# A fused attention and Mamba-2 kernel: output with tokens on the partitions, work moved from VectorE to GpSimd, decays from sums of logs

### What does this kernel compute?

```python
# layer 0, per image
h = group_norm(x, 8 groups); q, k, v = split(h @ qkv_w.T + qkv_b)
x1 = x + softmax(q @ k.T / sqrt(128)) @ v @ proj_w.T + proj_b
# layer 1, per image; tokens t, heads h (4 of 32 channels), state of 64
u = layer_norm(x1) ; z, xBC, dt = split(u @ in_w.T)
dt = softplus(dt + dt_bias); xs, B, C = split(silu(causal_conv4(xBC)))
dA = exp(dt * -exp(A_log))
state = state * dA[t] + dt[t] * xs[t] * B[t]        # scan over t
y = C[t] . state + Dp * xs
y = y * silu(z); y = y * rsqrt(mean(y*y) + eps) * rms_w
out = y @ out_w.T                                    # token x channel
attn = sigmoid(relu(mean_t(out) @ se1_w.T + se1_b) @ se2_w.T + se2_b)
result = x1 + out * attn                             # attn: one number per channel
```

### Which lines change?

The list ORDER is another one throughout. What the steps do changes as follows.

- Out is computed with tokens on the partitions (four matmuls of 128 columns in place of one of 512). ScalarE multiplies in `y_rstd` per tile (four activations) in place of YrT, YrB, y_rows, y_T, y_b and VectorE's o. The sum over tokens is taken by GpSimd (os) and TensorE (Pl).
- The gate is spread over all partitions by the second squeeze matmul (128 columns); VectorE makes `gated` in the place of `x_all`, which is free by then, and the residual is added in the token layout. XR is gone. The last sum is GpSimd's for the images 0 to 2 and VectorE's for the last one. The output leaves in the token layout and `y` no longer waits for the store of the image before.
- xob and h_lo of the images 1 to 3 move from VectorE to GpSimd.
- Cum makes the sums of logs with two matmuls of 16 columns, ScalarE exponentiates them (dec), they ride along in `dA_rows`, and Dec is one matmul of 512 columns.
- gn_stats1 is split: the statistics of the images 1 to 3 (gn_bs) stand between steps of the first image's attention. 14 matmuls that nobody reads (warm) are laid ahead of the first scores.

```diff
--- before.py
+++ after.py
@@ -33,8 +33,8 @@
...
-gn_stats0 kq_mm gn_mm10 vp_mm gn_dev0 gn_mm20 vp_ev gn_ve0 gn_pow0 gn_aff0 kq_ev h_hi0a win_s h_hi1a win_mm h0a h1a
-h_lo0a xob0a h_lo1a gn_stats1 Q0a V0a@1 q_hi0a q_lo0a gn_mm11 v0a xob1a Q1a S0a q_hi1a alog q_lo1a xob0b S1a V1a@1
-max0a gn_dev1 exp0a v1a S2a exp1a T0a@1 gn_mm21 pT0a S3a T1a@1 max1a PV0a pT1a PV1a exp2a T2a@0 inv0a res0a S4a pT2a
...
+gn_stats0 gn_mm10 vp_mm gn_dev0 gn_mm20 warm3 kq_mm gn_ve0 vp_ev gn_pow0 gn_aff0 win_s h_hi0a xob0a h0a h_hi1a h_lo0a
+h1a kq_ev warm11 Q0a h_lo1a V0a@0 q_hi0a gn_bs3 Q1a q_lo0a q_hi1a gn_bs1 S0a v0a V1a@1 q_lo1a v1a gn_bs2 S1a win_mm
+max0a gn_stats1 exp0a gn_mm11 exp1a S2a T0a@1 S3a pT0a T1a@1 max1a PV0a pT1a gn_dev1 PV1a exp2a exp3a T2a@1 alog S4a
+win_ev pT2a gn_mm21 S5a inv0a res0a T3a@0 max2a PV2a pT3a gn_ve1 PV3a exp4a gn_pow1 exp5a xob0b S6a inv1a gn_aff1
...
@@ -276,20 +275,18 @@
         scanned = sb("scanned", [P, 2, P, QUAD])
         stateT = sb("stateT", [P, 2, QUAD, P])
         yo = th[:, 0, :]
-        y_b = th[:, 1, :]
         y = sb("y", [P, TOKENS])
-        o_img, fin = y, y
+
+        o_tok = y[:, :].rearrange("p (i c) -> p i c", i=TILES)
+        o_sum = sb("o_sum", [P, 2, 2, P])
         y2 = xs
         sq = sb("sq", [P, TOKENS])
         dx = sq
         ms = sb("ms", [P, TILES])
         y_rstd = sb("y_rstd", [P, TILES])
-        y_rows = sb("y_rows", [P, 2, P])
-        y_T = sb("y_T", [P, 2, P], F32R)
         pooled = sb("pooled", [P, 2])
-        hdn = sb("hdn", [SE, 1])
-        tha = sb("tha", [P, 1])
-        att = sb("att", [P, 1])
+        hdn = sb("hdn", [P, 1])
+        th_att = sb("th_att", [P, P])
 
...
+
+        def gated(b, n):
+
+            return x_all[:, b * TOKENS + n * HALF:b * TOKENS + (n + 1) * HALF].rearrange("p (i c) -> p i c", i=QUAD)
+
+        def wait_h_lo(eng, b, k):
+
+            wait(eng, h_lo0_ready, 0, k if b == 0 else 2)
+            if b > 0:
+                wait(eng, h_lo_ready, b - 1, k)
...
-                    wait(sp, fin_ready, b, n + 1)
-                    sp.dma_start(out_d[b][:, half_of(n)], fin[:, half_of(n)]).then_inc(out_sent[n].sem, 16)
+                    four = slice(QUAD * n, QUAD * (n + 1))
+                    if b == BATCH - 1:
+                        wait(sp, fin_last, 0, n + 1)
+                    else:
+                        wait(sp, fin_ready, b, n + 1)
+                    sp.dma_start(out[b][:, four, :], res[:, b, four, :]).then_inc(out_sent[n].sem, 16)
...
+                elif kind == "xob" and b > 0:
+                    four = slice(QUAD * n, QUAD * (n + 1))
+                    pool.wait_ge(res_in[b].sem, 16)
+                    pool.wait_ge(vp_ready.sem, 1)
+                    pool.tensor_tensor(res[:, b, four, :], res[:, b, four, :],
+                                       ob_row[:, :].unsqueeze(1).broadcast_to([P, QUAD, P]), ALU.add
+                                       ).then_inc(xob_ready.sem, 1)
+                elif kind == "h_lo" and b > 0:
+                    wait(pool, h_ready, b, n + 1)
+                    wait(pool, h_hi_ready, b, n + 1)
+                    pool.tensor_tensor(h_lo[:, half], h32[:, half], h_hi[:, half].bitcast(F32), ALU.subtract
+                                       ).then_inc(h_lo_ready.sem, 1)
...
+                    wait(pool, o_ready, b - 1, n + 1)
...
+                elif kind == "os":
+
+                    wait(pool, o_ready, b, n + 1)
+                    wait(pool, filled["Pl"], b - 1, n + 1)
+                    pool.tensor_tensor(o_sum[:, n, :, :], o_tok[:, QUAD * n:QUAD * n + 2, :],
+                                       o_tok[:, QUAD * n + 2:QUAD * (n + 1), :], ALU.add).then_inc(o_sum_ready.sem, 1)
+                elif kind == "fin" and b < BATCH - 1:
+                    four = slice(QUAD * n, QUAD * (n + 1))
+                    wait(pool, gated_ready, b, n + 1)
+                    pool.tensor_tensor(res[:, b, four, :], res[:, b, four, :], gated(b, n), ALU.add
+                                       ).then_inc(fin_ready.sem, 1)
...
-                    wait(act, pooled_ready, b - 1, n + 1)
+                    wait(act, bc_ready, b - 1, n + 1)
...
-                    act.activation(dA[:, n, :], la[:, n, :], ACT.Exp, scale=1.0 / A_SCALE).then_inc(dA_ready.sem, 1)
+                    wait(act, dA_rows_step, b - 1, 2 * n + 2)
+                    act.activation(dA[:, n, 0:R], la[:, n, :], ACT.Exp, scale=1.0 / A_SCALE).then_inc(dA_ready.sem, 1)
+                elif kind == "dec":
+
+                    wait(act, dA_rows_step, b - 1, 2 * n + 2)
+                    bank = take(act, b, "Cum", n)
+                    act.activation(dA[:, n, R:2 * R], bank[:, 0:R], ACT.Exp, scale=1.0 / A_SCALE).then_inc(dec_ready.sem, 1)
...
-                    wait(act, dA_T_ready, b, n + 1)
-                    bank = take(act, b, "DAT", n)
...
                     wait(act, yo_ready, b - 1, n + 1)
                     bank = take(act, b, "Dec", n)
-                    act.activation(decay_in[:, half], bank[:, :], ACT.Exp, scale=1.0 / A_SCALE
-                                   ).then_inc(decay_ready.sem, 1)
+                    act.activation(decay_in[:, half], bank[:, :], ACT.Copy).then_inc(decay_ready.sem, 1)
...
-                elif kind == "y_b":
-                    wait(act, pooled_ready, b - 1, n + 1)
-                    bank = take(act, b, "YrB", n)
-                    act.activation(y_b[:, half], bank[:, :], ACT.Copy).then_inc(y_b_ready.sem, 1)
+                elif kind == "o":
+                    wait(act, y_rstd_ready, b, n + 1)
+                    bank = take(act, b, "Out", n)
+                    for c in range(QUAD):
+                        i = QUAD * n + c
+                        last = act.activation(o_tok[:, i, :], bank[:, tile(c)], ACT.Copy, scale=y_rstd[:, i:i + 1])
+                    last.then_inc(o_ready.sem, 1)
...
                     bank = take(act, b, "SeA", 0)
-                    act.activation(hdn[:, :], bank[0:SE, 0:1], ACT.Relu, bias=vec[0:SE, SE1B:SE1B + 1],
-                                   scale=1.0 / TOKENS).then_inc(hdn_ready.sem, 1)
+                    act.activation(hdn[0:SE, :], bank[0:SE, 0:1], ACT.Relu, bias=vec[0:SE, SE1B:SE1B + 1],
+                                   scale=2.0 / TOKENS).then_inc(hdn_ready.sem, 1)
...
 
+                    wait(act, gated_ready, b - 1, 2)
                     bank = take(act, b, "SeB", 0)
-                    act.activation(tha[:, :], bank[:, 0:1], ACT.Tanh, bias=col[:, HALF_SE2B:HALF_SE2B + 1], scale=0.5
-                                   ).then_inc(tha_ready.sem, 1)
+                    act.activation(th_att[:, :], bank[:, 0:P], ACT.Tanh, scale=0.5).then_inc(tha_ready.sem, 1)
...
+            rows = ident[:, 0:4 * R].rearrange("r (s k c h) -> r k s c h", s=2, k=2, c=QUAD)
+            for k in range(2):
+                V.tensor_reduce(row_head[:, k, :], rows[:, k].rearrange("r s c h -> r h s c"), AX.XY, ALU.add)
+                last = V.tensor_reduce(row_chunk[:, k, :], rows[:, k].rearrange("r s c h -> r c s h"), AX.XY, ALU.add)
+            step_done(last)
+            V.tensor_copy(pick_chunk[:, :], row_chunk[:, 0, :])
+            V.tensor_copy(head_sel[:, :, :], row_head[:, 1, :].unsqueeze(2).broadcast_to([P, HEADS, HEADDIM]))
+            V.tensor_copy(head_mask[:, :, 0], row_chunk[:, 1, :])
+            step_done(V.tensor_tensor(head_mask[:, :, 1:P], row_head[:, 0, :].unsqueeze(2).broadcast_to([P, HEADS, P - 1]),
+                                      row_chunk[:, 1, :].unsqueeze(2).broadcast_to([P, HEADS, P - 1]), ALU.add))
...
-                    for b in range(b0, b1):
+                    if n == 0:
                         for k in range(2):
-                            dve.wait_ge(x0_in[k].sem if b == 0 else x_in[b - 1].sem, 16)
-                            ins = V.bn_stats(gn_raw[:, b, k, :], x_all[:, b * TOKENS + k * HALF:
-                                                                      b * TOKENS + (k + 1) * HALF])
-                    step_done(ins)
+                            dve.wait_ge(x0_in[k].sem, 16)
+                            ins = V.bn_stats(gn_raw[:, 0, k, :], x_all[:, half_of(k)])
+                        step_done(ins)
+                    else:
+                        dve.wait_ge(gn_raw_ready.sem, BATCH - 1)
                     for b in range(b0, b1):
                         ins = V.bn_aggr(gn_mv[:, b, :], gn_raw[:, b, :, :])
                     ins.then_inc(gn_stats_done.sem, 1)
+                elif kind == "gn_bs":
+                    dve.wait_ge(x_in[n - 1].sem, 16)
+                    for k in range(2):
+                        ins = V.bn_stats(gn_raw[:, n, k, :], x_all[:, n * TOKENS + k * HALF:n * TOKENS + (k + 1) * HALF])
+                    ins.then_inc(gn_raw_ready.sem, 1)
...
-                if kind == "xob":
+                if kind == "xob" and b == 0:
...
-                                    ).then_inc(xob_ready.sem, 1)
```

(126 more changed lines are left out.)

197 lines of the change are left out of this document (95 added, 102 removed).

### What did one profiled run look like?

The page is one execution under the profiler, slowest core; times in us unless marked ns, Lnnn a source line. Parts: engine busy times, 40 slices in busy tenths (PEclk is TensorE's granted clock), DMA queues, the critical chain, the costliest instruction groups (busy, mean ns, idle before and its releaser), DMA issues.

```text
span 326.9 us, 6452 instructions
## 1 busy us (share of the span) xinstructions
PE 284.5 (87%) x2206; PEld 232.1 (71%) x2206; DVE 261.0 (80%) x586; ACT 187.3 (57%) x347; POOL 81.9 (25%) x99
## 2 busy tenths in 40 slices
PE   0598999999999999899999999999999988756663
PEld 0477897897879778676787877887987765445542
DVE  4674475997798978969989998988999988996523
ACT  1324577978786855666587656566574835641011
POOL 6000100001011025541502522162023176107340
PEclk9999999999999999999999999999999999996777
DMA  7900000000000000000000000000000010000101
GB/s 216 369 6 1 2 0 3 0 2 0 2 1 3 0 2 2 0 3 1 2 1 9 25 34 1 2 0 3 3 0 2 2 64 1 3 0 2 64 0 66
DMA packets 3791, 7.34 MB, mean 22 GB/s; under 512 B 656, under 2 KB 1584, under 8 KB 3760
## 3 DMA queue, kind: packets, MB, share of 16 engines
q1 hardware_dynamic: 3216, 6.72, 5.7%
q10 hardware_dynamic: 544, 0.21, 0.2%
HBM read 4.83 MB, written 2.10 MB: 21 GB/s over the span
## 4 chain that ended last, share of the span: by engine, by line
PE 57%; DVE 26%; issue 7%; ACT 4%; POOL 2%; DMA 2%; DVEq 1%; ACTq 0%; POOLq 0%
PE mamba L947 20%; PE attn_out L947 12%; PE scores L947 12%; PE turn L1015 6%; DVE L L872 4%; DVE pre L822 3%; DVE neg_max L784 3%; PE turn L947 2%; DMA out<-y 2%; DVE gn_raw L707 1%; PE mamba L1073 1%; DVE scanned L892 1%; DVE L L884 1%; DVE y L936 1%; DVE y L907 1%
## 5 line engine op out<-in xcount | busy, mean ns | idle before, releaser
L947 PE MATMUL attn_out<-values,pT 128*128 128x129 f32 x512 | 66.8, 276 | 0.3 <-DVE res L793 0.2
L947 PEld LDWEIGHTS attn_out<-values,pT 128*128 128x128 f32 x512 | 62.9, 191 | 4.2 <-issue 2.8
L533 ACT ACTIVATE probs<-scores,neg_max 128x512 f32<-128x512 f32 x64 | 42.8, 684 | 25.8 <-DVE neg_max L784 20.4
L784 DVE TENSOR_REDUCE neg_max<-scores 128x1 f32<-128x1024 f32 x32 | 39.0, 1218 | 15.5 <-PE scores L947 15.1
L539 ACT ACTIVATE pT<-turn 128x512 f32<-128x512 f32 x64 | 37.4, 594 | 14.4 <-PE turn L1015 8.9
L872 DVE TENSOR_TENSOR_SCAN L<-mamba,ident 128x512 f32<-128x512 f32 x32 | 38.2, 1212 | 2.3 <-PE mamba L947 2.1
L1015 PE MATMUL turn<-ident,probs 128*128 128x128 f32 x256 | 37.8, 273 | 0.0
L822 DVE SCALAR_TENSOR_TENSOR pre<-raw,vec,pre 128x512 f32<-128x512 f32 x48 | 37.5, 789 | 0.2
L947 PE MATMUL scores<-h_hi,q_hi 128*128 128x512 f32 x64 | 31.4, 491 | 3.4 <-ACT probs L533 2.5
L1015 PEld LDWEIGHTS turn<-ident,probs 128*128 128x128 f32 x256 | 30.2, 141 | 5.8 <-issue 3.3
L445 POOL TENSOR_TENSOR ln_rstd<-ln_var,neg_half 128x4 f32<-128x4 f32 x8 | 8.5, 1066 | 81.1 <-DVE ln_var L804 81.1
(11 more groups left out here) (189 smaller groups left out, 572.1 us busy)
## 6 DMA issues: line engine op xcount, KB each, us to landing
res<-in_x_tok SPq DMA_DIRECT2D x4, 512.0 KB, 8.1
out<-y SPq DMA_DIRECT2D x8, 256.0 KB, 2.0
x_all<-in_x SPq DMA_DIRECT2D x3, 512.0 KB, 8.0
x_all<-in_x SPq DMA_DIRECT2D x2, 256.0 KB, 3.2
winT<-in_in_wT SPq DMA_DIRECT2D x1, 194.0 KB, 6.4
wqkv<-in_qkv_w ACTq DMA_DIRECT2D x1, 192.0 KB, 3.6
wpT<-in_proj_wT SPq DMA_DIRECT2D x1, 64.0 KB, 3.6
ob_row<-in_proj_b SPq DMA_DIRECT2D x1, 64.0 KB, 5.5
```

What stands on the lines that cost most here:

```text
L533: act.activation(probs[:, i % 2, half_of(h)], scores[:, half_of(h)], ACT.Exp, bias=neg_max[:, i:i + 1]).then_inc(exp_done.sem, 1)
L784: V.tensor_reduce(neg_max[:, n:n + 1], scores[:, :], AX.X, ALU.max, negate=True).then_inc(max_ready.sem, 1)
L947: return T.matmul(o, w, v, start=start, stop=stop)
```

### How fast was the old version?

| | before |
|---|---|
| median of 3 runs | 328.7 us (328.65 to 328.84) |
| the profiled execution: own time, span | 328.64 us, 326.9 us |
| TensorE busy | 284.5 us (87%) |
| VectorE busy | 261.0 us (80%) |
| ScalarE busy | 187.3 us (57%) |
| GpSimd busy | 81.9 us (25%) |
| mean granted TensorE clock | 0.974 |
| chain that ended last | TensorE 57%, VectorE 26%, issue 7%, ScalarE 4%, GpSimd 2%, DMA 2% |

### Faster or slower?

The kernel now needs 3.6% less time.

| | before | after |
|---|---|---|
| median | 328.77 us (4 runs, 328.65 to 329.86) | 317.17 us (4 runs, 316.11 to 318.04) |
| ratio, 95% interval | | 0.9639 (0.9597 to 0.968) |
| profiled execution: time, span | 328.64, 326.9 us | 316.51, 314.8 us |
| TensorE, VectorE busy | 284.5, 261.0 us | 276.1, 247.4 us |
| ScalarE, GpSimd busy | 187.3, 81.9 us | 193.5, 110.4 us |

What follows compares the result with a forecast made beforehand. The prediction took TensorE to bound the middle. 328.7 us less 13 (TensorE), 3 (head) and 2 (store wait) gave 310.7; leaning back 2 us for gaps gave 313 us, range 305 to 322 us.

Steps and rivals of the forecast that it cites:

- 13 us come off TensorE: Middle: 21.0 us of TensorE work removed, 3.7 us put back for decays and about 4 us for small matmuls, leaving 13 us off.
- The decay term: Middle, TensorE: one 512-column matmul per half for the decays, 8 of 468 ns, puts back 3.7 us.
- The 4 us: Middle, TensorE: new small matmuls (sums of logs, pooling) cost about 4 us, estimated from earlier 16-column and 1-column records.
- TensorE's busy time is worth its own length: Middle: TensorE is the limit, busy 39.17 of 40 us, so the 13 us saved there count in full.
- VectorE will not take over: Middle: VectorE, close behind TensorE at 35.58 of 40 us, loses some 18 us and will not become the limit.
- GpSimd's own part: GpSimd gets about 28 us more busy time on top of 81.9 us, far from full.
- The fear that GpSimd's queue makes TensorE idle as much as it saved: Rival: GpSimd's in-order steps delay scores and Mamba, the output chain stretches the tail; time 331 us; chance of slower 0.05.
- 3 us at the head from spreading the statistics: Head: 3.58 us of statistics stand in the chain; spread out, 3 us of them are won.
- 2 us from a wait for the store that is gone: Near the end: the last image's y no longer waits 2.04 us for a store, counted as 2 us won.

### Why was the prediction right, and where its terms were off?

The kernel went from 328.77 to 317.17 us, a ratio of 0.9639 (0.9597 to 0.968). Forecast were 313 us with a range of 305 to 322 us, faster. The direction held, and so did the mechanism in the attention stretch; the gain was 11.6 us where 15.7 us were forecast. The largest term was 6 us too large, and the range of 17 us was wide enough to take that in.

**The main cause.** In its attention stretch (between the first and the last row maximum) the kernel is bound by TensorE, and the changed kernel asks less of TensorE, in a list that fits the new steps. Between the first and the last row maximum the kernel before took 229.9 us with TensorE busy for 221.0 us; the changed kernel takes 214.3 us with 206.4 us busy. Part of that time is work that went behind the last maximum, image d's attention for the most part, and the stretch there grew from 70.4 to 78.2 us. Over both, 6.5 of the 7.8 us won are TensorE's busy time, and 7.0 us is what the exchanged groups of matmuls come to. The other 4.3 us of the 12.1 us by which the span shrank were won before the first maximum. Over the whole span TensorE's busy time fell by 8.4 us and its idle time by 3.7 us. A load of unread matmuls in three of the four images that made TensorE busy for 17.8 us more took the changed kernel back to 328.85 us, a ratio of 0.9978 (0.9939 to 1.0016): between the maxima 12.0 us more busy time cost 10.5 us. That shows the bound; what the list itself is worth is not shown (last step below).

**"13 us come off TensorE": mis-sized, the largest miss of the forecast.** The forecast took off 21.0 us (turns, spreading, small decay matmuls), put back 3.7 us for the new decay matmul and 4 us for the new small ones (sums of logs and pooling). The decay term measured 4.1 us. The small ones measured 8.6 us: pooling 5.3, sums of logs 3.3. The output in four matmuls (0.6 us more) and the gate over all partitions (0.7 us more) had been put at nothing. So 7.0 us came off, not 13. The 4 us were to come from the mean of the 16-column and 1-column records of the kernel before, and they do not: those 40 records kept TensorE busy for 4.9 us (2.3, 1.5 and 1.1 us), 0.12 us each, which for the 48 new records gives 5.9 us. They were not like the new ones either. The 16 cheapest, 1.1 us, have weights of 32 columns, while each of the 32 pooling records needs a weight load of 128 columns, 192 ns in the median. Between the maxima a one-column pooling record added 131 ns of busy time, the same as an output record of 128 columns; behind the last maximum, where the pooling stands alone between waits, 16 of them took 3.2 us, 200 ns each. The old decay matmuls had weight loads of 32 columns, 110 ns, and their 256 records took 8.4 us, 33 ns each. The Trainium skill, "TensorE: Matmul & The Clock Gate", section "LDWEIGHTS (loading the stationary operand)", says that the load goes by the weight's columns and not by the contraction. The trace agrees in direction: 192 ns against 110 ns for 128 and 32 columns, and 182 ns in the mean for a weight of 32 rows and 128 columns.

**"TensorE's busy time is worth its own length": held nearly in the middle (0.88 us per microsecond), not at the end.** The forecast claimed it for the middle, but took the whole saving at full price, also the part in the last image. With an unread load in the last image alone, whose records kept TensorE busy for 7.0 us, the kernel took 319.96 us, 2.8 us more. Behind the last maximum TensorE is busy for 57.3 of 78.2 us, and the chain that ends last passes through all engines.

**"VectorE will not take over": held.** With the residual sums and the low parts of h put back on VectorE (busy 7.6 us more) the time was 317.31 us, no difference. VectorE's busy time fell by 13.6 us over the span, where some 18 us had been forecast for the middle alone; nothing hung on the size. GpSimd's own part was right: 28.5 us more busy time, forecast 28. The fear that GpSimd's queue makes TensorE idle as much as it saved did not come true, as its idle time fell from 42.4 to 38.7 us.

**"3 us at the head from spreading the statistics": the size at the first maximum was near, the rest of the step was not.** The first maximum came 4.3 us earlier. With the statistics put back ahead of q it was 3.9 us later, but the end moved by 1.1 us only, inside the interval; with the unread warming matmuls also taken out, 2.6 us at the first maximum and 1.6 to 2.3 us at the end. The forecast took 3 of VectorE's 3.58 us as gone from the chain. Of these, 2.38 us stand in the changed kernel's chain too: two of the three pairs of statistics, 1.19 us each, lie directly ahead of the first maximum. So 1.2 us left the chain, and that the size of the step came near has other causes, which is luck. With the statistics put back they delay the scores through TensorE's queue, because the matmul that waits for them stands ahead of the second half of q. And the forecast left out the clock. In the kernel before, the first scores ran at half speed:

```profile
23.49 0.63 PE L947 MATMUL scores<-h_lo,q_hi 128*128 128x512 f32 x1
```
```profile
19.79 0.39 PE L998 MATMUL scores<-h_lo,q_hi 128*128 128x512 f32 x1
```

The first is before, the second after: the same matmul in 0.63 and in 0.39 us, the lower and the higher of the two levels, 1.2 and 2.4 GHz, although the profile's clock row has no reading below full speed there. The Trainium skill, same page, section "What's actually happening", says that the low level is the default and that activity releases it; the trace agrees, as the records fell to 0.39 us by 17.2 us with the warming matmuls and by 21.1 us without them. In the changed kernel this was worth 1.3 us at the first maximum and nothing clear of the noise at the end (318.08 us without them). Why the kernel before stays at the lower level until 26.3 us is open.

**"2 us from a wait for the store that is gone": the wait is gone, its worth is open.** That wait of 2.04 us is no longer in the chain, nor are two more of 2.01 and 2.06 us that stood in it behind the last maximum and that the forecast did not count. From the end of the last y to the end of the span it takes 14.6 us where it took 15.9 us, although pooling, four activations and a second pass over the output have come into it. But the whole stretch behind the last maximum grew by 7.8 us, so no gain there shows in the sum, and no run puts the wait back alone.

**Not priced: the list.** The forecast treated the new list as neutral. The same steps in the list of the kernel before, adapted with room around the new steps, took 345.55 us, a ratio of 1.0475 (1.0438 to 1.0512); with the pooling steps right behind the output 363.97 us. With the room, TensorE was busy for 288.0 us, 11.9 us more than in the changed kernel, and idle for 56.4 us in place of 38.7 us. So taking the work off TensorE did not help in that list; that the new order's room for longer chains (sums, exponentials, rows, turn, decay) makes the difference is likely and not shown. How much the best list for the new steps wins over the best one for the old steps stays open; no run here separates it.

### What carries over to other kernels?

Count a small float32 matmul by what its records add to the busy time, and take that from one with as many weight columns: here a one-column record added as much as one of 128 columns (131 ns), and one with 32 weight columns far less. Price saved TensorE time by stretch, from a load that is put in and nowhere read: here 0.88 us per microsecond while TensorE is full, and 0.4 us per microsecond of load in the last image. When a step is spread out, look in the new chain whether it has left it. Warm TensorE only in time in which it would wait: in another list, where the same matmuls stood in front of ready work, the kernel with them and the spread statistics was 0.9% slower.

### What did the runs show of the hardware beyond that?

- TensorE's half speed at the start is in the durations before it is in the clock row: 0.63 us a record until 26.3 us in the kernel before, with the row at full. With the warming matmuls kept and the statistics put back, the records went from 0.39 to 0.63 us some 1.4 us behind an idle time of 2.27 us.
- More work raised the granted clock: with the load in the last image the stretch behind the last maximum had 0.93 where it had 0.85, and a load that itself kept TensorE busy for 7.0 us raised the busy time there by 2.2 us. All four executions show it: their mean clock was 0.981 or 0.982, against 0.96 to 0.97 without the load.
- The same sum of 128x512 elements (res<-res,ob_row) takes 1280 ns on GpSimd (images b to d) and 684 ns on VectorE (image a); with images b to d put back on VectorE it took 854 ns there. The output sum takes 1277 ns on GpSimd and 684 ns on VectorE; in this kernel, where GpSimd is busy for 35% of the span, moving the residual sum and h_lo there costs nothing that can be measured.
